# Converted weight tiles written straight into the matmul's buffers during the first token block

**Trace summary.** One profiled execution on the slowest core, in us unless ns is written; L12 is line 12 of the kernel. 1 busy time (PEld: TensorE's weight loads), 2 busy tenths in 40 slices (PEclk: granted clock), 3 DMA queues, 4 the chain that ended last, 5 costly groups with the idle time before them and its releaser, 6 DMA issues.

```text
span 8224.8 us, 84559 instructions; the slowest of 8 cores (8129.9 to 8224.8 us)
## 1 busy us (share of the span) xinstructions
PE 6796.5 (83%) x30208; PEld 2989.6 (36%) x30208; DVE 2111.6 (26%) x3584; ACT 921.1 (11%) x1330; POOL 387.3 (5%) x630
## 2 busy tenths in 40 slices
PE   3446334489989997999989998999799998999798
PEld 1112111134434443444434443444344443444343
DVE  3333322222321152113211232115211331123210
ACT  1000100001111111101011111111100101111110
POOL 1111111100000000000000000000000000000000
PEclk8778666799989998999989998999899999999899
DMA  7888888877544845475635754484547564565447
GB/s 224 281 285 266 275 281 294 289 260 236 184 154 152 278 152 184 152 244 187 213 122 191 239 187 148 152 278 151 184 153 234 194 201 134 179 231 177 158 154 246
DMA packets 431577, 1707.58 MB, mean 208 GB/s; under 512 B 48976, under 2 KB 49072, under 8 KB 397760
## 3 DMA queue, kind: packets, MB, share of 16 engines
q1 hardware_dynamic: 350208, 1275.22, 47.3%
q0 software_dynamic: 80960, 426.95, 15.7%
HBM read 1548.87 MB, written 153.11 MB: 207 GB/s over the span
## 4 chain that ended last, share of the span: by engine, by line
PE 72%; DMA 17%; DVE 5%; issue 3%; ACT 2%; DVEq 0%; POOLq 0%; POOL 0%; ACTq 0%; SPq 0%
PE pb L325 72%; DMA win_s<-qo 5%; DMA wg_s<-qo 4%; DMA wd_s<-qo 3%; DMA wu_s<-qo 2%; DMA wout_s<-qo 2%; ACT xnT L592 1%; DVE bnb L469 1%; DVE gsc L524 1%; DMA out<-gsc 1%; DVE xres L527 1%; DVE gsc L567 0%; ACT xn L616 0%; ACT xnT L621 0%; DVE qi L527 0%
## 5 line engine op out<-in xcount | busy, mean ns | idle before, releaser
L325 PE MATMUL pb<-xnT,wb 128*128 128x512 bf16 x19456 | 4390.7, 390 | 761.1 <-DVE actb L549 404.8
L325 PEld LDWEIGHTS pb<-xnT,wb 128*128 128x128 bf16 x19456 | 1937.1, 100 | 3210.8 <-issue 1052.2
L325 PE MATMUL pb<-wb,actb 128*128 128x512 bf16 x9728 | 2242.1, 393 | 227.0 <-DVE gsc L567 66.7
L325 PEld LDWEIGHTS pb<-wb,actb 128*128 128x128 bf16 x9728 | 973.7, 100 | 1494.0 <-issue 528.7
L549 DVE SCALAR_TENSOR_TENSOR actb<-pb,suct,gsc 128x512 bf16<-128x512 f32 x352 | 264.4, 751 | 2083.7 <-PE pb L325 2079.8
L630 ACT ACTIVATE gsc<-pb,sgct 128x512 f32<-128x512 f32 x352 | 241.8, 687 | 2612.2 <-PE pb L325 2612.1
L325 PE MATMUL pb<-idmt,xn 128*128 128x128 bf16 x1024 | 164.8, 286 | 422.0 <-ACT xn L616 166.0
L284 POOL DMA_DIRECT2D out<-gsc x128 | 69.2, 540 | 6416.1 <-DVE gsc L567 6394.4
L602 ACT ACTIVATE gsc<-gsc 128x512 f32<-128x512 f32 x256 | 161.2, 629 | 1762.9 <-DVE gsc L508 1762.8
L508 DVE TENSOR_SCALAR gsc<-pb 128x512 f32<-128x512 f32 x256 | 177.1, 692 | 584.5 <-PE pb L325 581.3
L325 PEld LDWEIGHTS pb<-idmt,xn 128*128 128x128 bf16 x1024 | 78.7, 113 | 511.5 <-issue 510.6
(11 more groups left out here) (88 smaller groups left out, 1305.7 us busy)
## 6 DMA issues: line engine op xcount, KB each, us to landing
wb<-wd_s SPq DMA_DIRECT2D x704, 512.0 KB, 5.3
wb<-win_s SPq DMA_DIRECT2D x512, 512.0 KB, 3.5
wb<-wout_s SPq DMA_DIRECT2D x512, 512.0 KB, 4.8
wb<-wg_s SPq DMA_DIRECT2D x352, 512.0 KB, 3.3
wb<-wu_s SPq DMA_DIRECT2D x352, 512.0 KB, 3.3
qi<-winT POOLq DMA_DIRECT2D x32, 1024.0 KB, 9.4
xb<-winT POOLq DMA_DIRECT2D x32, 1024.0 KB, 9.0
win_s<-qo POOLq DMA_DIRECT2D x64, 512.0 KB, 6.4
```

The source lines that it names most:

```text
L325: i = E.matmul(out_ap, lhsT, rhs, start=start, stop=stop) if E else None
```

**Starting point.**

| what | value |
|---|---|
| time, median of 2 runs | 9261.43 us (9150.61 to 9372.25) |
| time of the profiled execution | 8226.68 us |
| span of its slowest core | 8224.8 us |
| TensorE busy | 6796.5 us (83%), mean granted clock 0.899 |
| VectorE busy | 2111.6 us (26%) |
| 500 to 800 us: TensorE busy, DMA engines busy | 164.91 of 300 us, 0.89 |
| 1300 to 1500 us: the same | 94.43 of 200 us, 0.88 |
| 5200 to 6200 us: the same | 935.60 of 1000 us, 0.56 |

**Reference program.**

```python
def _L0_attn_ref(x, gamma, beta, W_in, W_out, dt):      # W_in (8192, 2048), W_out (2048, 4096), float32
    xn = layernorm(x) * gamma + beta
    z, gate = split(xn @ W_in.T, 2)
    out = z * sigmoid(clip(z)) * softmax(-dt) * silu(clip(gate))
    return out @ W_out.T + x
def _L0_ffn_ref(x, wq_gate, s_gate, wq_up, s_up, wq_down, s_down):   # int32, 0 to 255, 5632 hidden
    W = lambda wq, s: (wq.astype(float32) - 128.0) * s[:, None]
    return (silu(x @ W(wq_gate, s_gate).T) * (x @ W(wq_up, s_up).T)) @ W(wq_down, s_down).T
x = x + _L0_attn_ref(layernorm(x), ...)
x = x + _L0_ffn_ref(layernorm(x), ...)
```

**Patch.** Items of `win`, `wg` and `wu` are converted straight into the `wb` buffer in which TensorE reads them, and the scratch store reads from there; SyncE skips these 152 slabs in block 0. Items of `wout` and `wd` still go through `qo` and HBM. VectorE now waits, before it converts into a `wb` buffer, for TensorE's last read of it (`su`) and for the store out of it (`wqst`). The conversions behind the layer norm of half P2 = 0 are gone and nine are left behind P2 = 1; the steps h = 0 to 40 have three each. TensorE's wait for a slab is tied to the conversion (`alias`), and block 1's slab loads wait for the store counter as well.

```diff
@@ gen_gpsimd
-                ii = E.dma_start(item_dst(i_), qo[i_ % 2][:, :]) if E else None
+                if p0_direct(ITEMS[i_][0]):            # kind in ("win", "wg", "wu")
+                    st_src = wb[slab_of_item(i_) % NWB][:, :]
+                else:
+                    st_src = qo[QOSLOT[i_]][:, :]
+                ii = E.dma_start(item_dst(i_), st_src) if E else None
@@ gen_sync
+                    if p == 0 and p0_direct(kind):
+                        g += 1
+                        continue
                     if g >= NWB:
                         u.wait(E, f"su:{g - NWB}")
-                    if p == 0:
+                        gprev = g - NWB
+                        if gprev < NS0:
+                            pk = slab_list(0)[gprev][0]
+                            if p0_direct(pk):
+                                u.wait(E, f"wqst:{item_of_slab(pk, slab_list(0)[gprev][1])}")
+                    if p <= 1:
                         u.wait(E, f"cf:{item_of_slab(kind, item[1])}")
@@ conv_op
                 u.wait(E, f"qld:{i_}")
-                if i_ >= 2:
-                    u.wait(E, f"wqst:{i_ - 2}")
                 kind = ITEMS[i_][0]
+                if p0_direct(kind):
+                    g_ = slab_of_item(i_)
+                    out_ap = wb[g_ % NWB][:, :]
+                    if g_ >= NWB:
+                        u.wait(E, f"su:{g_ - NWB}")
+                        pk, px = slab_list(0)[g_ - NWB][0], slab_list(0)[g_ - NWB][1]
+                        if p0_direct(pk):
+                            u.wait(E, f"wqst:{item_of_slab(pk, px)}")
+                else:
+                    out_ap = qo[QOSLOT[i_]][:, :]
+                    if QOPREV[i_] is not None:
+                        u.wait(E, f"wqst:{QOPREV[i_]}")
...
+                if p0_direct(kind):
+                    u.alias(f"sl:{slab_of_item(i_)}", f"wqts:{i_}")
@@ gen_vector2
-                    if p == 0:
-                        for k in range(18):
-                            conv_op(3 * NZ + 18 * P2 + k)
+                    if p == 0 and P2 == 1:
+                        for k in range(9):
+                            conv_op(3 * NZ + k)
...
-                    if p == 0 and h < 32:
-                        for i_ in range(3 * NZ + 36 + 3 * h, 3 * NZ + 36 + 3 * h + 3):
+                    if p == 0 and h <= 40:
+                        for i_ in range(3 * NZ + 9 + 3 * h, 3 * NZ + 9 + 3 * h + 3):
                             conv_op(i_)
```

More of the change, by code:

```diff
@@ L61, in wait, with alias @@
         E.wait_ge(self.sems[sem], val)
+    def alias(self, name, existing):
+        if not self.emit:
+            self.lab[name] = self.lab[existing]
+        else:
+            assert self.lab[name] == self.lab[existing]
 def build_program():
@@ L194, in item_src, with p0_direct, slab_of_item @@
             return wqd[idx * 128:(idx + 1) * 128, :]
+        def p0_direct(kind):
+            return kind in ("win", "wg", "wu")
+        def slab_of_item(i_):
+            kind, idx = ITEMS[i_]
+            if kind == "win":
+                return idx
+            if kind == "wout":
+                return 2 * NZ + idx
+            if kind == "wg":
+                return 4 * NZ + 2 * idx
+            if kind == "wu":
+                return 4 * NZ + 2 * idx + 1
+            return 4 * NZ + 2 * NH + idx
+        QOSLOT = {}
+        _qct = 0
+        for _i, (_k, _x) in enumerate(ITEMS):
+            if not p0_direct(_k):
+                QOSLOT[_i] = _qct % 2
+                _qct += 1
+        QOPREV = {}
+        _last = {0: None, 1: None}
+        for _i in sorted(QOSLOT):
+            QOPREV[_i] = _last[QOSLOT[_i]]
+            _last[QOSLOT[_i]] = _i
         def item_dst(i_):
@@ L296, in gen_sync @@
             g = 0
+            NS0 = len(slab_list(0))
             for p in range(NP):
@@ L448, in conv_op @@
                 u.wait(E, f"qld:{i_}")
-                if i_ >= 2:
-                    u.wait(E, f"wqst:{i_ - 2}")
                 kind = ITEMS[i_][0]
+                if p0_direct(kind):
[6 more added lines that the diff above has]
+                            u.wait(E, f"wqst:{item_of_slab(pk, px)}")
+                else:
+                    out_ap = qo[QOSLOT[i_]][:, :]
+                    if QOPREV[i_] is not None:
+                        u.wait(E, f"wqst:{QOPREV[i_]}")
                 if kind in ("win", "wout"):
-                    op(lambda i_=i_: E.tensor_copy(qo[i_ % 2][:, :], ring_f32[i_ % 4]), f"wqts:{i_}")
+                    op(lambda: E.tensor_copy(out_ap, ring_f32[i_ % 4]), f"wqts:{i_}")
                 elif kind in ("wg", "wu"):
-                    op(lambda i_=i_: E.tensor_single_scalar(qo[i_ % 2][:, :], ring_i32[i_ % 4], -128.0, OP.add), f"wqts:{i_}")
+                    op(lambda: E.tensor_single_scalar(out_ap, ring_i32[i_ % 4], -128.0, OP.add), f"wqts:{i_}")
                 else:
-                    op(lambda i_=i_: E.scalar_tensor_tensor(qo[i_ % 2][:, :], ring_i32[i_ % 4], -128.0,
-                                                            sdbt[:, :], OP.add, OP.mult), f"wqts:{i_}")
+                    op(lambda: E.scalar_tensor_tensor(out_ap, ring_i32[i_ % 4], -128.0,
+                                                      sdbt[:, :], OP.add, OP.mult), f"wqts:{i_}")
+                if p0_direct(kind):
+                    u.alias(f"sl:{slab_of_item(i_)}", f"wqts:{i_}")
             u.wait(E, "dtin")
```

**Forecast.** Block 0 was taken as bound by its conversion stream, paced by GpSimd's DMA queue. Savings of about 100 us (attention), 75 us (`wout` halves) and a shorter later stretch made about 180 us: 9261 to 9080 us, range 8870 to 9270.

**Effect.** Change in run time: -2.8%.

The changed kernel takes 0.9718 of the time of the kernel before, with a 95% interval of 0.9684 to 0.9752: 2.8% faster, about 232 of 8226 us. In some executions, whatever the kernel, some cores show a lower granted clock and take longer; such executions, to which the two timed runs of before (9150.61 and 9372.25 us) belong by their length, and in a profile such cores (granted clock 0.73 or 0.74 up to 800 us, elsewhere 0.77 to 0.83), are left out of what follows. The undisturbed executions took 8217.6 to 8230.4 us before and 7972.7 to 8020.1 us after.

A forecast was written before the change was run, and what follows sets the result against it.

The forecast's parts named there:

- The pace of the stream: Block 0's conversion stream: GpSimd's queue takes over most of the freed 16.5%, an item going from 6.7 to 5.6 us.
- The attention part and the `wout` halves: Block 0: 90 attention items at 1.1 us less save about 100 us; `wout` halves without conversions about 75 us.
- The end of the gate and up steps: Block 0's down projection starts near 1530 us instead of 1709, after a 25 us tail; about 180 us off.
- The base and the range: Whole kernel: from 9261 us to 9080 us, range 8870 to 9270, as earlier timed runs lie 220 us apart.
- The other seven blocks: The blocks other than block 0: they stay as they are.
- The way in which it would have ended slower: Block 0: GpSimd's store chain stays at 6.7 us an item, net cost 65 us, 9325 us; over 2% slower: 0.06.
- The moved conversions: Block 0, behind the `wout` halves: 36 items move there; 128 items at 5.6 us take 717 us, against 761 before.

The follow-up runs named there:

- run 36: Not a run label: words from "the conversions had run 36 items ahead of the steps", said of the kernel before; no time or ratio belongs to it.

**Why the prediction was right in its mechanism and wrong in its numbers.**

The main cause of the 2.8% is the DMA traffic that left block 0: the 152 reloads of weight slabs, 79.7 MB of SyncE's queue, shared the 16 DMA engines with GpSimd's queue, whose loads and stores set the pace of block 0. With exactly these loads put back into the changed kernel, into a buffer that nobody reads, it took 0.9992 of the time of the kernel before (0.9962 to 1.0022). With the same loads cut to 4 KB in the kernel before, and its waits, buffers and order kept, block 1 started 187 us earlier, where the whole change brings 231 us, and the one time that can be compared was 7976.5 us against 8157.5 to 8224.1 us. Whether the DMA engines themselves or the memory behind them set the limit was not separated.

Two steps of the prediction failed: the base of 9261 us, and the end of the gate and up steps, where it took the end of the conversion stream for the start of the down projection.

- **The pace of the stream: right.** The prediction let GpSimd's queue take over most of the freed time and put an item at 5.6 us. Between 1150 and 1450 us the profile has 5.63 us an item, after 6.58. GpSimd's queue went from 72.4% to 84.6% of the engines' time. The Trainium skill, "DMA: Bandwidth & Descriptors", section "Queues, rings and completion order", says that each DMA engine takes turns between the queues that have work for it. The trace agrees as far as the sharing goes: with the reloads put back SyncE's queue had 20.8% of the time and GpSimd's 68.8%, without them GpSimd's had 84.6%; the taking of turns itself no run here shows.
- **The attention part and the `wout` halves: right.** About 100 and 75 us were predicted; the stages shrank by 101.6 and 79.5 us.
- **The end of the gate and up steps: this term was mis-sized.** The prediction said that the down projection "should start near 1530 us instead of 1709". It started at 1537.9 us; the 1709 was wrong. The row at 1708.87 us is one merged piece of 320 matmuls, ten steps of 32, and lasts 72.8 us: the conversions had run 36 items ahead of the steps, so ten steps were left for TensorE when the stream ended. The down projection of before started at 1782.9 us, 75 us behind the last conversion. With nine items of lead one step was left, and the down projection started 11 us behind the last conversion. So of the gain up to there 181 us are the earlier end of the stream, and 64 us, which the prediction did not count, the shorter tail: 245 us and not 179. That 1530 lies close to 1537.9 is in part luck: the prediction's own terms (948 less 100 and 75, then 717 for 128 items and 25 for the tail) give 1515 us; the stream began 25 us later than these terms have it, took 730 us for 132 items, and its tail was 14 us shorter. The down projection gave 14.8 us back: 7.3 us in waits for `wd` slabs, 8.0 us in a longer busy time of TensorE (166.0 to 174.0 us), at a mean granted clock of 0.89 in place of 0.93. 230.2 us remain.
- **The base and the range: wrong.** 9080 us with 8870 to 9270 us was built on 9261 us, the middle of two timings 220 us apart. The kernel before takes about 8226 us, as its profiled execution with 8226.68 us beside them had hinted and from which every row of the sum was read, and the changed kernel about 7986 us (the middle of its six such runs).
- **The other seven blocks: half right.** They were to stay as they are. From the start of block 1 to the end, cores 4 to 7 took 6208 to 6215 us in both profiles, but cores 0 to 3 took 6281 to 6291 us after 6237 to 6259, so that the span of the slowest core shrank by 206 us and not by 230. Why is open.
- **The way in which it would have ended slower: did not occur.** It had the queue held by its own chain of stores, at 6.7 us an item and a loss of 65 us. With the wait of every conversion for the store two items before put back into the changed kernel, every wait of the stores and conversions was for a store, and an item still took 5.70 us. The chain of stores was as long as the traffic made it. The 65 us do not follow from the prediction's terms either: 128 items at 6.7 us are 858 us, which less 761 and 75 is 22 us, or 47 us with the tail of 25. The new places moved alone, at 6.69 us an item, started block 1 19 us later.
- **The moved conversions.** Moved alone in the kernel before, they changed nothing: 1.0014 (0.9953 to 1.0074), since the stretch freed in the `wout` halves was spent behind them. The stream does not use that stretch: in the changed kernel no item is converted from 625 to 798 us, and the DMA engines are busy for 63% of the time (630 to 800 us). With the reloads cut as well, block 1 started at 1721 us instead of 1765. But the cores of the two profiles overlap (1669 to 1759 and 1718 to 1812 us), and the two single times that can be compared go the other way, 8036.1 us with the new places and 7976.5 us without, on two chips. So what the places are worth once the reloads are gone is not shown, and how the rest of the gain divides between them and the direct writing stays open.

**What to carry to other kernels.**

When a chain of transfers sets the pace, look at which queues share the DMA engines in that stretch before shortening the chain: here a reload that nobody read cost as much as one that was used (0.9992 of the time before). The name of a wait is not its cause: a wait for stores came and went here while the pace moved by some 0.1 us an item (medians of the cores 5.55 and 5.67), less than the cores of one kernel differ. And before a start time in a merged chain is used as the end of a stage, read the count and the length of that piece.

**What the runs showed of the hardware that was not expected.**

One queue by itself kept the engines a little less busy than two. With loads of 1 MB and stores of 512 KB on GpSimd's queue alone, the engines were busy for 84.6% of the time at 280 GB/s; with SyncE's loads beside them it was 88.9% (72.4 + 16.5) at 291 GB/s (145.6 MB in 500 us). But in bytes the single queue is not slower as such: in the kernel before with the slab loads cut and the new places, GpSimd's queue moved 88.10 MB in 300 us, 294 GB/s, at 85.2%. On the slowest cores of the eight profiles the queues together moved 271 to 295 GB/s between 1150 and 1450 us, with the reloads or without, so that the pace went by the bytes of an item: 87.18 MB for 45 stores before, 83.75 MB for 53 after. What holds the total at that level was not tried.
